# A graph network on one core: rectified rows scanned from PSUM, 17 instead of 25 parked chunks, an earlier destination pass, loops written out

**Profile.** How to read it: one execution, slowest core, us unless ns; L and a number is a source line. 1 busy time by engine, 2 the same in 40 slices (tenths; PEclk the granted TensorE clock), 3 DMA queues, 4 the chain that set the end, 5 groups by cost and what they waited for, 6 DMA issues and landing times.

```text
span 2538.1 us, 40507 instructions
## 1 busy us (share of the span) xinstructions
PE 1743.3 (69%) x9906; PEld 1246.3 (49%) x9906; DVE 1716.6 (68%) x5656; ACT 1139.1 (45%) x2655; POOL 1755.0 (69%) x1778
## 2 busy tenths in 40 slices
PE   4655666998878988867778756888878877860000
PEld 2325665666645665546656545555555555540000
DVE  7777887787757777756676644989888878870000
ACT  7961111555535555313333325767666666640000
POOL 0037777777777777717777777777777777766776
PEclk7558999999989999878899877999999999985555
DMA  0016766776767576565666624454555545433221
GB/s 23 1 49 151 168 163 164 211 213 178 220 179 206 169 225 194 158 159 147 168 175 167 190 85 135 154 156 152 148 150 156 143 145 152 141 95 114 90 90 51
DMA packets 374366, 370.40 MB, mean 146 GB/s; under 512 B 47379, under 2 KB 289950, under 8 KB 374210
## 3 DMA queue, kind: packets, MB, share of 16 engines
q1 hardware_dynamic: 317762, 259.71, 34.8%
q0 software_dynamic: 56448, 109.10, 16.8%
HBM read 239.45 MB, written 135.79 MB: 148 GB/s over the span
## 4 chain that ended last, share of the span: by engine, by line
POOL 38%; issue 19%; DVE 19%; PE 12%; DMA 5%; ACT 5%; DVEq 1%; SPq 0%; POOLq 0%; ACTq 0%
POOL GX L698 20%; POOL hsrc L698 6%; POOL out_dram L765 6%; POOL park L720 3%; PE bank L948 2%; DMA GX<-in_x_dram,col_i 2%; DVE stats L1372 2%; ACT normed L1042 2%; ACT normed L1043 2%; PE bank L874 2%; POOL x_prime L765 2%; PE bank L795 2%; PE bank L878 1%; DVE hsrc L1523 1%; PE bank L919 1%
## 5 line engine op out<-in xcount | busy, mean ns | idle before, releaser
L698 POOL DMA_INDIRECT GX<-mean_product,lookup x392 | 414.8, 1058 | 119.5 <-issue 118.6
L698 POOL DMA_INDIRECT GX<-in_x_dram,col_i x196 | 186.2, 950 | 210.6 <-issue 209.4
L874 PE MATMUL bank<-h,wt 128*128 128x512 f32 x588 | 308.9, 636 | 1.0 <-ACT h L1056 0.7
L1072 ACT ACTIVATE logv<-mv,eps 128x4 f32<-128x4 f32 x245 | 72.2, 295 | 486.5 <-DVE mv L1377 486.4
L765 POOL DMA_INDIRECT x_prime<-normed,col_i x196 | 197.0, 1005 | 118.9 <-DVE normed L1388 65.9
L765 POOL DMA_INDIRECT out_dram<-XN,col_i x196 | 193.1, 985 | 75.8 <-issue 49.0
L698 POOL DMA_INDIRECT GX<-in_edge_attr_dram,col_i x196 | 187.6, 957 | 61.7 <-issue 59.3
L698 POOL DMA_INDIRECT hsrc<-x_prime,lookup x196 | 188.9, 964 | 59.7 <-issue 59.7
L698 POOL DMA_INDIRECT hsrc<-x_prime,col_i x196 | 185.6, 947 | 59.7 <-issue 59.7
L1410 DVE TENSOR_TENSOR_SCAN seg<-flag,seg,hsrc 128x512 f32<-128x512 bf16 x98 | 126.4, 1290 | 120.2 <-ACT hsrc L1087 116.5
L894 PEld LDWEIGHTS bank<-wt,h 128*128 128x128 f32 x1176 | 151.8, 193 | 49.9 <-issue 48.0
(11 more groups left out here) (219 smaller groups left out, 4621.9 us busy)
## 6 DMA issues: line engine op xcount, KB each, us to landing
mean_product<-prod SPq DMA_DIRECT2D x147, 256.0 KB
hsrc<-mean_product SPq DMA_DIRECT2D x147, 256.0 KB, 4.9
XN<-in_x_dram SPq DMA_DIRECT2D x98, 256.0 KB
x_prime<-normed SPq DMA_DIRECT2D x98, 256.0 KB, 3.3
XN<-x_prime SPq DMA_DIRECT2D x98, 256.0 KB
out_dram<-normed SPq DMA_DIRECT2D x98, 256.0 KB, 2.5
flag<-same_dst_row SPq DMA_DIRECT2D x147, 128.0 KB, 4.5
XN<-low_row SPq DMA_DIRECT2D x98, 128.0 KB
```

Of the source, the lines that this page charges most:

```text
L698: pool.indirect_dma_start(buf[:, c.slot(U), t, :], None, table, bass.IndirectOffsetOnAxis(ap=cols[:, at:at + 1], axis=0)).then_inc(sig.of( ...
L874: last = pe.matmul(psum[:, :], wt[:, T_R[i], :], before[:, c.slot(2), :], start=True, stop=not dst_phase)
```

**Old kernel.**

- median of 3 runs: 2542.1 us (2539.62 to 2543.8)
- profiled execution, its own time: 2539.86 us
- its span: 2538.1 us
- busy PE / DVE / ACT / POOL: 1743.3 / 1716.6 / 1139.1 / 1755.0 us
- chain of waits: POOL / issue / DVE / PE / DMA: 38% / 19% / 19% / 12% / 5%
- GpSimd idle in front of direct gathers (L698), put down to issue: 118.6 us over 392 of them

**Task.**

```python
def _sage_conv(x, src, dst, Wl, bl, Wr):
    msg = x[src]
    summed = segment_sum(msg, dst, num_segments=50000)
    cnt = segment_sum(ones(25000), dst, num_segments=50000)
    mean = summed / maximum(cnt, 1.0)[:, None]
    return mean @ Wl.T + bl + x @ Wr.T
h = relu(_sage_conv(x, ...0)); h = relu(_sage_conv(h, ...1)); h = _sage_conv(h, ...2)
x = _layernorm(x + h)              # x: 50000 x 128, float32; 25000 edges
x = _layernorm(x + attention(x, edge_attr_128, ...))
```

**Patch.**

- In `mean1` and `mean2` the turned rows alternate between banks 5 and 4 and ScalarE writes the rectified rows back in place; VectorE scans them from PSUM. In `mean1` a second activation writes them to `hsrc` too, in `mean2` `hsrc` is no longer written. The products use bank 3 alone instead of 3 and 4.
- 17 chunks instead of 25 are parked (even chunks 0 to 32): 5 with `mean1`, 8 with `mean2`, 4 behind it. The other 32 are gathered directly in `dst`.
- The first five loads of `PL` and the first parked loads are issued within `mean2`. Table look-ups of `dst` run one step ahead of `chain_y` instead of eight, behind the chain in each step.
- Loops of the engines are written out in place of loops of 8 chunks. Some semaphores are merged or split for it.

```diff
-def run(eng, phase, stages, count, to_end=True, middle=None):
...
-    with eng.Fori(0, whole) as j:
-        for u in range(U):
-            for lead, f, _ in stages:
-                f(At(phase, j, u + lead))
...
+def unrolled(phase, stages, count, middle=None):
...
+        NPARK = 17
+        PARKED = [2 * i for i in range(NPARK)]
...
-            first = {"mean1": 0, "mean2": 12}[phase]
-            after = {-1: 3, U - 1: 3} | {k: 1 for k in range(13, NC, 6)}
...
+            order, at = {}, {"mean1": 0, "mean2": 5, "dst": 13}[phase]
+            for k, n in {"mean1": ((-1, 3), (20, 1), (36, 1)), "mean2": ((-1, 6), (20, 1), (36, 1)), "dst": ((-1, 4),)}[phase]:
...
+        def prod_bank(c):
+
+            return 3 + c.slot(2) if c.phase == "mean0" else 3
...
             def pl_load(c):
-                sp.wait_ge(u2_done.of(c), u2_done.after(c, U))
+                if c.index() < U:
+                    read = At("mean2", 0, 3 * c.index() + 3)
+                    sp.wait_ge(m_seg.of(read), m_seg.after(read))
...
-            unrolled("dst", [(11, low_load), (6, parked_load), (4, pl_load)], NC)
...
+            unrolled("mean2", [(6, flag_load), (DENSE + 8, second(x_load)), (6, parks_stored("mean2")), (1, prod_store), (DENSE, second(x_store)),
+                               (0, early(pl_load, 40, 5)), (0, early(parked_load, 41, U))], NC)
+            added.end(sp, "dense")
+            unrolled("dst", [(5, parks_stored("dst")), (5, low_load), (6, later(parked_load, U)), (4, later(pl_load, 5))], NC)
...
             def mean_turn(c):
...
-                    pe.wait_ge(m_h.of(c), m_h.after(c, 1))
-                    psum = bank[5]
+                pe.wait_ge(m_h.of(c), m_h.after(c, 2))
+                pe.wait_ge(m_seg.of(c), m_seg.after(c, 2))
...
-            run(pe, "dst", [(9, look_up), (4, chain_t), (3, chain_1), (2, chain_2), (1, chain_y)], NC)
+            unrolled("dst", [(4, chain_t), (3, chain_1), (2, chain_2), (1, chain_y), (2, look_up)], NC)
...
-                    act.activation(h, bank[5][:, :], ACT.Relu, bias=bcol[:, i - 1:i]).then_inc(m_h.of(c), 1)
+                    if i == 1:
+                        act.activation(h, bank[turn_bank(c)][:, :], ACT.Relu, bias=bcol[:, 0:1])
+                    act.activation(bank[turn_bank(c)][:, :], bank[turn_bank(c)][:, :], ACT.Relu, bias=bcol[:, i - 1:i]).then_inc(m_h.of(c), 1)
...
             def mean_seg(c):
...
-                    rows = take_cols(hsrc, c.index() * CH, CH)
+                rows = bank[turn_bank(c)][:, :]
...
-            run(dve, "dst", [(10, look_hot_rows), (9, look_take), (1, add_gathered), (0, norm)], NC)
+            unrolled("dst", [(1, add_gathered), (3, look_hot_rows), (2, look_take), (0, norm)], NC)
```

More of the change, by code:

```diff
@@ L81, in _had @@
                 break
-            had += -(-(chunks - slot) // self.n)
+            had += self._count(chunks, slot, None)
             if name == phase:
@@ L85, in _had, with _count @@
         return had
+    def _count(self, chunks, slot, upto):
+        if isinstance(chunks, list):
+            return len([i for i in chunks if i % self.n == slot and (upto is None or i <= upto)])
+        return -(-(chunks - slot) // self.n)
     def of(self, c):
@@ L92, in after @@
         assert ago % self.n == 0
+        for name, chunks in self.phases:
+            if name == c.phase and isinstance(chunks, list):
+                slot = c.slot(self.n)
+                return (self._had(c.phase, slot, False) + self._count(chunks, slot, c.index()) - ago // self.n + self.credit) * self.by
         return (c.use(self.n) + (self._had(c.phase, c.slot(self.n), False) + 1 - ago // self.n + self.credit)) * self.by
@@ L108, in end @@
             eng.wait_ge(self.sems[slot], (self._had(phase, slot, True) + self.credit) * self.by)
-def run(eng, phase, stages, count, to_end=True, middle=None):
+def unrolled(phase, stages, count, middle=None):
     stages = [(*one, count)[:3] for one in stages]
-    whole = min(chunks - 1 - lead for lead, _, chunks in stages) // U
-    def single(s):
+    for s in range(-max(lead for lead, _, _ in stages), count):
+        if s == 0 and middle:
+            middle()
         for lead, f, chunks in stages:
             if 0 <= s + lead < chunks:
[L121 to L126, removed]
-    with eng.Fori(0, whole) as j:
-        for u in range(U):
-            for lead, f, _ in stages:
-                f(At(phase, j, u + lead))
[L131 to L140, removed]
+                f(At(phase, (s + lead) // U, (s + lead) % U, s + lead == chunks - 1))
 def take(ap, start, n):
@@ L177, in gnn_kernel @@
     attended = dram("attended", (EP, D))
-    parked = dram("x_at_dst", (-(-NC // 2), P, TPC * D))
+    parked = dram("x_at_dst", (17, P, TPC * D))
     prod_table = [dram(f"mean_product{i}", (EP + ZEROS, D)) for i in range(3)]
@@ L327, in gnn_kernel @@
         CONST = 10
+        LOADED = 16 * (len(W_FILES) + H + 3)
         go = sem("go")
@@ L339, in gnn_kernel @@
         turned = sem("turned")
-        keys_out, near_in, rows_out = sem("keys_out"), sem("near_in"), sem("rows_out")
+        keys_moved, rows_out = sem("keys_moved"), sem("rows_out")
         keys_made, flags_made = sem("keys_made"), sem("flags_made")
@@ L371, in gnn_kernel @@
         MEANS = [(f"mean{i}", NC) for i in range(3)]
-        NPARK = -(-NC // 2)
+        NPARK = 17
+        PARKED = [2 * i for i in range(NPARK)]
+        DIRECT = [("dstx", [i + 1 for i in range(NC) if i not in PARKED])]
         PARK = [("park", NPARK)]
@@ L378, in gnn_kernel @@
         ATT2, ATT3 = [("attend", 2 * NC)], [("attend", 3 * NC)]
-        gathered = signal("gathered", U, 64, MEANS + ATT, 0)
-        dst_in = signal("dst_in", 4, 64, [("dst", NC - NPARK)], 0)
+        gathered = signal("gathered", U, 64, MEANS + DIRECT + ATT, 0)
         m_turned = signal("m_turned", 2, 1, MEANS)
@@ L388, in gnn_kernel @@
         x_in = signal("x_in", U, 16, NODES + REST)
-        pl_in = park_out = signal("pl_in_or_park_out", U, 48, PARK + DST)
+        pl_in = signal("pl_in", U, 48, DST)
+        park_out = signal("park_out", 2, 16, PARK)
         t_done, t_kept = signal("t_done", 2, 1, CHAIN), signal("t_kept", 2, 1, CHAIN)
@@ L399, in gnn_kernel @@
         n_done = signal("n_done", 2, 1, CHAIN)
-        x_out = parked_in = signal("x_out_or_parked_in", 4, 16, [("dense", NN), ("dst", NPARK), ("attend", NN)])
+        x_out = signal("x_out", 4, 16, NODES)
+        parked_in = signal("parked_in", 4, 16, PARK)
         e_done, e_out = signal("e_done", 1, 1, ATT), signal("e_out", 2, 16, ATT)
@@ L430, in parks_behind, with in_ring @@
         def parks_behind(phase):
-            first = {"mean1": 0, "mean2": 12}[phase]
-            after = {-1: 3, U - 1: 3} | {k: 1 for k in range(13, NC, 6)}
[L434 to L437, removed]
-            return order
+            order, at = {}, {"mean1": 0, "mean2": 5, "dst": 13}[phase]
+            for k, n in {"mean1": ((-1, 3), (20, 1), (36, 1)), "mean2": ((-1, 6), (20, 1), (36, 1)), "dst": ((-1, 4),)}[phase]:
+                order[k] = [parking(i) for i in range(at, at + n)]
+                at += n
+            return order
+        def in_ring(c):
+            return At("dstx", 0, c.index() + 1, per=NC + 1)
         def parking(i):
@@ L456, in turn_bank @@
         def turn_bank(c):
-            return (5, 2)[c.slot(2)]
+            return (5, 2 if c.phase == "mean0" else 4)[c.slot(2)]
+        def prod_bank(c):
+            return 3 + c.slot(2) if c.phase == "mean0" else 3
         def hold(eng, name):
@@ L519, in _ @@
             for h in range(H):
-                sp.dma_start(wexp_rows[HD * h:HD * (h + 1), :], Wexp[h:h + 1, :].to_broadcast([HD, H])).then_inc(small_loaded, 16)
+                sp.dma_start(wexp_rows[HD * h:HD * (h + 1), :], Wexp[h:h + 1, :].to_broadcast([HD, H])).then_inc(w_loaded, 16)
             for i, b in enumerate((bl0, bl1)):
-                sp.dma_start(bcol[:, i:i + 1], b.rearrange("(p a) -> p a", a=1)).then_inc(small_loaded, 16)
-            sp.dma_start(b2[:, :], bl2.rearrange("(a n) -> a n", a=1).to_broadcast([P, D])).then_inc(small_loaded, 16)
+                sp.dma_start(bcol[:, i:i + 1], b.rearrange("(p a) -> p a", a=1)).then_inc(w_loaded, 16)
+            sp.dma_start(b2[:, :], bl2.rearrange("(a n) -> a n", a=1).to_broadcast([P, D])).then_inc(w_loaded, 16)
             for i in range(2):
@@ L534, in _ @@
             for w in range(2):
-                sp.dma_start(key_row[w][1:SORT + 1].rearrange("(p f) -> p f", f=LINE), keyf[:, w, :]).then_inc(keys_out, 16)
-            sp.wait_ge(keys_out, 32)
+                sp.dma_start(key_row[w][1:SORT + 1].rearrange("(p f) -> p f", f=LINE), keyf[:, w, :]).then_inc(keys_moved, 16)
+            sp.wait_ge(keys_moved, 32)
             sp.wait_ge(zero_out, 16 * (4 + 2 * ZEROS // P))
@@ L539, in _ @@
                 for side in range(2):
```

(113 more changed lines are left out.)

13 lines of the change are left out of this document (6 added, 7 removed).

**Predicted.** GpSimd's issue of indirect DMAs was taken to carry the chain from `mean0` on, with TensorE then bounding `mean1` and `mean2`. Savings of 70 + 33 - 14 = 89 us gave 2453 us, between 2420 and 2500.

**After the run.** New time over old: 1.1349, so slower.

| | before | after |
|---|---|---|
| median | 2540.86 us | 2884.88 us |
| ratio | | 1.1349, 95% interval 1.1329 to 1.1369 |
| span of the profiled execution | 2538.1 us | 2883.8 us |
| last scan of the mean passes starts | 1075.5 us | 1091.8 us |
| first and last residual add of `dst` | 1127.0, 1498.6 us | 1114.9, 1844.0 us |

The kernel is 344 us slower. The adds mark the destination pass: it begins 12.1 us earlier and lasts 729.1 us instead of 371.6, that is 15.2 us for a chunk instead of 7.7. The two make 357.5 - 12.1 = 345.4 us, and the spans differ by 345.7: the whole loss lies in this pass, and the rest cancels. From the last scan of the mean passes to the first add it took 51.5 us before and takes 23.1 us now, so this front is 28.4 us shorter; the pass begins only 12.1 us earlier because the last scan comes 16.3 us later.

The account below looks back on a forecast made before the run.

Parts of the forecast that it names:

- early loads and fewer look-ups in front leave perhaps 15, so about 33 saved: Start of `dst`: GpSimd's 47.7 us wait for the first normed chunk falls to perhaps 15, about 33 us saved.
- a scan from SBUF holds up GpSimd's gathers and one from PSUM doesn't: `mean1`, `mean2`: four gathers take 5.73 us beside the SBUF scan, 4.9 with a scan from PSUM.
- TensorE's 5.5 us for a chunk: `mean1`, `mean2`: TensorE then bounds; without its 0.46 us wait for ScalarE a chunk takes about 5.5 us.
- about 600 us for both, 70 saved: `mean1` plus `mean2`: 270 us for 49 chunks and some 30 us filling and draining each, against some 670 before.
- The strongest way to a loss that was named: `mean1`, `mean2` stay at 670 us, `dst` pays 39 us in full, 33 back at the border: 2548 us.
- the 39 named: `dst`: full price of eight more directly gathered chunks, 32 issues at 1.22 us, with no slack absorbing any.
- The chance of 0.05 for slower: Whole kernel: chance given to a slower result, beside 0.91 for faster and 0.04 for the same.
- The eight more chunks gathered directly: `dst`: 32 more issues, 39 us, of which slack absorbs some 25; 14 us lost.

**Why the prediction was wrong.**

The prediction was a gain of 89 us (2453 us); the kernel lost 344 us (2540.86 to 2884.88, ratio 1.1349, 1.1329 to 1.1369).

**The main cause: the load of the look-up rows makes the sync queue late with the product loads.** The change put the look-ups of the destination pass one step ahead of the chain's last product. The row load in the sync queue then waits for look-up rows that VectorE makes only behind the residual add of the current step. The loads of the stored products that TensorE needs in the very next step stand behind that wait in the same program, so they left only after that add, and TensorE stood about 8 us in each of 42 chunks for them (335.2 us in all). The latency of the load became part of nearly every chunk: 15.2 us instead of 7.7, the pass 729.1 us instead of 371.6. Two runs show it from both sides. With the row load four steps ahead instead of five, and nothing else altered, the changed kernel took 2580.15 us instead of 2884.88. With only the look-ups moved, the kernel before took 2905.65 us instead of 2542.1.

The Trainium skill, "DMA: Bandwidth & Descriptors", section "Anatomy of one DMA", says that any semaphore wait happens on the issuing sequencer before dispatch. The trace agrees: the product loads have no wait for the look-up of their own, yet leave the sync engine 1.45 us after the look-up rows are begun. Its page "SBUF — State Buffer", on the DMA setup-cost knee, puts a fixed cost of about 2 us on a transfer, or 2.6 us for 256 KB by its fit, as an estimate. Here a product load of 256 KB took 3.6 to 7.1 us to land, 4.6 in the median, issued as one of three in a row; the measurement decides. Before the change it was 3.6 to 7.1 us too, 4.9 in the median, so the load did not become slower, it was issued too late.

**The step that failed, in the prediction's words:** "early loads and fewer look-ups in front leave perhaps 15, so about 33 saved". It counted only the front of the destination pass, and there its result was not far off: from the last scan of the mean passes to the first add of the pass it took 51.5 us before and 23.1 us in the changed kernel, 28.4 us less; 19.6 of them came with the late look-ups alone (31.9 us). The wait of GpSimd from which the term was read, 47.7 us, fell only to 31.2, not to 15. What the step left out, and so put at nothing, is the price of a short lead in the steady part: 357.5 us in this pass. The diff showed the wait: the row load ran 5 ahead and its semaphore came from the look-up rows of 3 ahead, which VectorE makes in the same step behind the add for 1 ahead, while the product loads ran 4 ahead, behind it in the queue. Before, the same load ran 11 ahead and waited for the look-up rows of 9 ahead, which VectorE made in its step before this one, ahead of the add.

**The mean passes: the mechanism was right, the gain was not.** The prediction said that a scan from SBUF holds up GpSimd's gathers and one from PSUM doesn't. That is so: the gather beside the scan took 1.68 us before and 0.94 us with the scan from PSUM, and the mean over all gathers of the two passes fell from 1058 to 948 ns, 43.3 us in all. The Trainium skill, "SBUF — State Buffer", section "SBUF: two separate sides", describes a port pair that VectorE and GpSimd take from each other for a whole instruction; a VectorE instruction with two inputs in SBUF takes it only against a GpSimd instruction that reads SBUF. The scan read both its inputs of 512 columns from SBUF before and only one of them after, and the two times agree with that, if issuing a gather counts as such a read; no run here shows that part.

The wrong term was TensorE's 5.5 us for a chunk, "about 600 us for both, 70 saved". In the first of the two passes it was 6.14 us in the changed kernel (scans at 601.07 and 607.21 us), more than the 5.8 before: the products had one bank left instead of two, and TensorE waited 0.66 us in a chunk for VectorE to empty it. In the second pass, with the same one bank, a chunk took some 5.7 us (scans at 901.55, 907.30, 912.87) and this wait came to 5.4 us over 200 us, against 21.8 over 200 us in the first. The passes differ in ScalarE's second activation: the scan waited 1.17 us for ScalarE in the first pass and 0.67 in the second. So the second activation seems to be what makes the one bank too few; no run took the two apart.

With the mean passes changed alone, the kernel took 2543.14 us against 2542.1 (ratio 1.0006, 0.9996 to 1.0015), and GpSimd spent its gain waiting 47.0 us at the border of the two passes for the last product store. In the whole change the passes even ended 16.3 us later than before (last scan 1091.8 us instead of 1075.5); with only the row loads altered in the destination pass behind them it was 9.4 (1084.9), so some 7 us of this vary from run to run. GpSimd stood 57.5 us at their border for a parking store. Splitting the six parking gathers there, besides the row loads, brought the last scan 16.1 us forward and gave back 13.8 us (2566.36 us instead of 2580.15).

**The other side.** The strongest way to a loss that was named, no gain in the mean passes and the full price of the direct gathers, came to 2548 us. The first half of it happened; the destination pass cost 61.5 us even with the row loads four steps ahead, not the 39 named, and the collapse had no place in it. The chance of 0.05 for slower came from looking at the pace of engines alone and not at the order of waits in the sync queue.

**The eight more chunks gathered directly** were put at 14 us. With the row loads four steps ahead the destination pass was still 61.5 us longer than before (433.1 against 371.6 us), and TensorE waited 100.4 us in it for rows of `x` gathered directly, before 59.2. That the fewer parked chunks cause it is argued from these waits and from 32 issues more at 1.3 us each (some 41 us); parking 25 chunks in that kernel was not tried, so the share of the later look-ups in the 61.5 us stays open.

**Loops written out** were given no term. The collapse of the destination pass appears with the loops kept, and so do the 6.2 us for a chunk in the first of the two mean passes, so neither needs loops written out. What they are worth by themselves no run shows.

**What to carry to other kernels.**

For each queue that one engine issues in order, write down for every wait in it which step of which engine it waits for, and what stands behind it: a load with a lead of four steps has no lead if the wait ahead of it is met only in the current step. When a stage is moved closer to its use to shorten the front of a pass, check the steady part for such a closed loop. An engine that issues faster gains nothing until the next border if another engine sets when the table behind that border is complete.

**What the runs showed of the hardware.**

With TensorE stopped in nearly every chunk, its granted clock over the destination pass was 0.72 instead of 0.90, that is more of the time at 1.2 GHz and less at 2.4. The first work after a wait of 8 us ran at about half speed: the same pair of matmuls with 512 columns took 1.91 us right behind the wait and 1.02 us six us later, and the eight of 128 columns that ended the wait took 2.08 us, against 1.05 us in a chunk of the kernel with the row loads four ahead. So here a wait cost TensorE more than its own length.

A gather issued beside a scan with both inputs in SBUF took 1.68 us, and 0.94 us beside one that reads its rows from PSUM.
